# AV five tiles behind the scores, six buffers of squared scores, and low-rank factors on more partitions

**Trace summary.** How to read it: one execution, slowest core, us unless ns; L and a number is a source line. 1 busy time by engine, 2 the same in 40 slices (tenths; PEclk the granted TensorE clock), 3 DMA queues, 4 the chain that set the end, 5 groups by cost and what they waited for, 6 DMA issues and landing times.

```text
span 2138.9 us, 26841 instructions; the slowest of 8 cores (2126.6 to 2138.9 us)
## 1 busy us (share of the span) xinstructions
PE 1929.6 (90%) x8834; PEld 759.0 (35%) x8834; DVE 1042.4 (49%) x1613; ACT 855.0 (40%) x1026; POOL 448.2 (21%) x515
## 2 busy tenths in 40 slices
PE   6897987888987899999867889999999999999998
PEld 2332332222322333322222234444444444444443
DVE  2675887766689777788759731111110101020202
ACT  2464765765422466677533421212222121313130
POOL 1121221221156412222225421111010101010201
PEclk9998998999999999999978999999999999999999
DMA  8656554357466443344485465020202111110101
GB/s 130 149 135 146 155 150 131 100 128 149 122 188 181 131 112 116 114 124 128 125 222 163 133 191 169 30 69 30 70 30 59 40 50 50 50 60 20 60 10 49
DMA packets 118023, 228.35 MB, mean 107 GB/s; under 512 B 59282, under 2 KB 59538, under 8 KB 115186
## 3 DMA queue, kind: packets, MB, share of 16 engines
q1 hardware_dynamic: 109042, 195.03, 30.2%
q0 software_dynamic: 8848, 31.63, 8.7%
HBM read 182.21 MB, written 58.98 MB: 113 GB/s over the span
## 4 chain that ended last, share of the span: by engine, by line
PE 72%; DVE 10%; DMA 8%; issue 6%; POOL 2%; ACT 2%; SPq 0%; DVEq 0%; POOLq 0%; ACTq 0%
PE ps_s L924 20%; PE ps_a L976 10%; PE ps_f L976 10%; PE ps_a L718 8%; PE ps_f L341 8%; PE ps_s L674 6%; PE ps_f L365 5%; DVE a_ph L700 3%; DMA a_bc<-recscr 3%; PE ps_f L616 3%; DVE a_QO L776 2%; DMA recscr<-g_rec 2%; PE ps_f L497 2%; DMA g_den<-a_nd 1%; ACT a_ph L685 1%
## 5 line engine op out<-in xcount | busy, mean ns | idle before, releaser
L685 ACT ACTIVATE a_ph<-ps_s 128x1024 bf16<-128x1024 f32 (+1 forms) x576 | 560.7, 976 | 506.8 <-PE ps_s L674 505.4
L931 ACT ACTIVATE b_h<-ps_s,g_bfc,g_scl 128x512 bf16<-128x512 f32 x256 | 199.1, 778 | 649.1 <-PE ps_s L924 649.1
L924 PE MATMUL ps_s<-b_xT,b_Wfc 128*128 128x512 bf16 x2048 | 444.0, 379 | 0.0
L718 PE MATMUL ps_a<-a_ph,a_V 128*65 128x512 bf16 (+3 forms) x1280 | 354.0, 366 | 94.4 <-DVE a_ph L700 73.5
L700 DVE TENSOR_TENSOR a_ph<-a_ph 128x1024 bf16<-128x1024 bf16 (+1 forms) x576 | 399.9, 719 | 24.9 <-ACT a_ph L685 12.8
L341 PE MATMUL ps_f<-a_xT,a_wqk 128*128 128x512 bf16 x1024 | 307.5, 396 | 35.5 <-DMA a_xT<-xT 16.9
L692 POOL TENSOR_TENSOR a_ph<-a_ph,g_mask 128x256 bf16<-128x256 bf16 x256 | 196.4, 785 | 498.6 <-ACT a_ph L685 497.7
L981 DVE SCALAR_TENSOR_TENSOR g_x<-ps_a,g_scl,g_x 128x512 f32<-128x512 f32 x32 | 24.0, 751 | 566.1 <-PE ps_a L976 566.1
L924 PEld LDWEIGHTS ps_s<-b_xT,b_Wfc 128*128 128x128 bf16 x2048 | 200.4, 98 | 241.6 <-issue 0.2
L674 PE MATMUL ps_s<-a_QO,a_K 64*128 64x512 bf16 (+3 forms) x1280 | 226.3, 367 | 2.6 <-ACT a_QO L351 2.5
L976 PE MATMUL ps_a<-b_Wp,b_h 128*128 128x512 bf16 x1024 | 224.4, 379 | 0.0
(11 more groups left out here) (47 smaller groups left out, 937.1 us busy)
## 6 DMA issues: line engine op xcount, KB each, us to landing
a_w<-wfc SPq DMA_DIRECT2D x64, 512.0 KB, 5.7
a_w<-wpF SPq DMA_DIRECT2D x64, 512.0 KB, 4.5
a_bc<-recscr SPq DMA_DIRECT2D x64, 256.0 KB, 4.4
g_x<-x SPq DMA_DIRECT2D x32, 512.0 KB, 4.0
x1scr<-g_x SPq DMA_DIRECT2D x32, 512.0 KB, 4.0
g_x<-x1scr SPq DMA_DIRECT2D x32, 512.0 KB, 3.2
out<-g_x SPq DMA_DIRECT2D x32, 512.0 KB, 2.6
a_wqk<-wqk POOLq DMA_DIRECT2D x16, 512.0 KB, 7.4
```

The costliest lines, as they stand in the source:

```text
L685: s_read[sl] = P.op("scalar", lambda E: E.activation(dst, src, AF.Softplus, scale=HS ** -0.5), waits=[tok, ph_av[q]])
L718: tok = P.op("tensor", lambda E, c0=c0, n=n, off=off, x0=x0, hd=hd, fin=fin: E.matmul(ps_a[0:65, hd * 512 + c0: hd * 512 + c0 + n], V4[:, ...
L924: tok = P.op("tensor", lambda E, cc=cc, c0=c0: E.matmul(ps, b_Wfc[:, c0:c0 + 128], b_xT[:, (g % 2) * 4096 + cc * 512:(g % 2) * 4096 + (cc ...
L931: h_tok[(g, f)] = P.op("scalar", lambda E: E.activation(b_h[:, f * 512:(f + 1) * 512], ps, AF.Gelu, bias=g_bfc[:, f:f + 1], scale=g_scl[:, ...
```

**Starting point.**

| what | value |
|---|---|
| time, median of 3 runs | 2137.82 us (2136.74 to 2203.0) |
| profiled execution: its own time, and its span on the slowest core | 2140.47 us, 2138.9 us |
| spans of the 8 cores | 2126.6 to 2138.9 us |
| busy, share of the span: TensorE, VectorE, ScalarE, GpSimd | 90%, 49%, 40%, 21% |
| chain of work that ended last: TensorE, VectorE, DMA | 72%, 10%, 8% |
| squares of scores on VectorE (L700) | 576, the first starts at 26.2 us, the last at 1222.2 us |
| first stretch of the chain that is feed-forward matmuls alone | starts at 1267.07 us |

**Computes.**

```python
# x: 16 x 2048 x 1024, 16 heads of 64
scores = einsum('bhqd,bhkd->bhqk', q, k) * 64 ** -0.5
p = softplus(scores); p = p * p * causal
attn = p / (p.sum(-1, keepdims=True) + 1e-9)
x = layernorm(x + out_proj(einsum('bhqk,bhkd->bhqd', attn, v)))
# W is fake-quantized; A, B are the low-rank factors (rank 16), added times 2
h = gelu(x @ Wq_fc.T + b_fc + 2 * (x @ A_fc.T) @ B_fc.T)      # 1024 -> 4096
h = h @ Wq_proj.T + b_proj + 2 * (h @ A_proj.T) @ B_proj.T    # 4096 -> 1024
x = layernorm(x + h)
```

**Change tried.** AV is emitted five units behind the scores, not three, and `a_ph` has six buffers, not four. The square stays two units behind the scores. To make room, the low-rank factors in `a_lo2` and `a_lo1`, which stood on partitions 0 to 15 and 32 to 47, stand in two halves, on partitions 0 and 64 and on 32 and 96, and `a_lo2` has half as many columns; this takes two more loads, one more step of `do_lora`, and one more place in the order of the weight loads (70 for 69).

```diff
@@ -175,10 +175,10 @@
         a_wqk = at("a_wqk", 2 * 2048, BF16, R2 + 53248)
         a_wv = at("a_wv", 4096, BF16, R2 + 61440)
         a_K = at("a_K", 2 * 2048, BF16, R3)
-        a_ph = at("a_ph", 4 * 1024, BF16, R3 + 8192)
-        a_nd = at("a_nd", 2 * 1024, F32, R3 + 16384)
-        a_bc = at("a_bc", 1024, F32, R3 + 24576)
-        a_lo2 = at("a_lo2", 4096, BF16, R3 + 28672)
+        a_ph = at("a_ph", 6 * 1024, BF16, R3 + 8192)
+        a_nd = at("a_nd", 2 * 1024, F32, R3 + 20480)
+        a_bc = at("a_bc", 1024, F32, R3 + 28672)
+        a_lo2 = at("a_lo2", 2048, BF16, R3 + 32768)
         a_w = at("a_w", 3 * 1024, F32, R4)
         a_wb = at("a_wb", 2 * 1024, BF16, R4 + 12288)
         g_x = at("g_x", 4 * 1024, F32, R5)
@@ -253,10 +253,11 @@
 
         def load_late():
 
-            k_lo.append(P.dma("gpsimd", msem("afc"), lambda E: E.dma_start(
-                out=a_lo1[0:16, :], in_=d_afc)))
-            k_lo.append(P.dma("gpsimd", msem("apj"), lambda E: E.dma_start(
-                out=a_lo2[32:48, :], in_=d_apj)))
+            for h in range(2):
+                k_lo.append(P.dma("gpsimd", msem(f"afc{h}"), lambda E, h=h: E.dma_start(
+                    out=a_lo1[64 * h:64 * h + 16, :], in_=d_afc)))
+                k_lo.append(P.dma("gpsimd", msem(f"apj{h}"), lambda E, h=h: E.dma_start(
+                    out=a_lo2[64 * h + 32:64 * h + 48, :], in_=d_apj[:, h * 2048:(h + 1) * 2048])))
             k_wo.append(P.dma("gpsimd", msem("wo"), lambda E: E.dma_start(out=a_wo[:, :], in_=d_wo)))
             k_bias.append(P.dma("sync", msem("bias"), lambda E: E.dma_start(
                 out=g_bias[:, :], in_=d_bo.broadcast_to([128, C]))))
@@ -392,8 +393,9 @@
         for i in range(32):
             w_src.append((d_wpF[i * 128:(i + 1) * 128, :], 0, 128))
         for i in range(4):
-            w_src.append((d_bfcT[:, i * 1024:(i + 1) * 1024], 0, 16))
-        w_src.append((d_bpjT, 32, 16))
+            w_src.append((d_bfcT[:, i * 1024:(i + 1) * 1024], 64 * (i // 2), 16))
+        for h in range(2):
+            w_src.append((d_bpjT, 64 * h + 32, 16))
         for i in range(64):
             w_src.append(w_src[i])
         w_tok = {}
@@ -453,9 +455,11 @@
             k = 64 + i
             o = w_take(k)
             if i < 4:
-                dst, p0, c = a_lo2[0:16, i * 1024:(i + 1) * 1024], 0, 2
+                p0, c = 64 * (i // 2), 2
+                dst = a_lo2[p0:p0 + 16, (i % 2) * 1024:(i % 2 + 1) * 1024]
             else:
-                dst, p0, c = a_lo1[32:48, :], 32, 3
+                p0, c = 64 * (i - 4) + 32, 3
+                dst = a_lo1[p0:p0 + 16, :]
             t = P.op("vector", lambda E: E.tensor_scalar(
                 dst, a_w[p0:p0 + 16, o:o + 1024], g_scl[p0:p0 + 16, c:c + 1], None, ALU.mult),
                 waits=[w_tok[k], scl_tok[0]])
@@ -472,7 +476,7 @@
 
             if i >= 64:
                 return
-            k = 69 + i
+            k = 70 + i
             o = w_take(k)
             z = a_w[:, o:o + 1024]
             wz_tok[i] = P.op("vector", lambda E: E.tensor_scalar(
@@ -482,7 +486,7 @@
         def merge_half(m):
 
             i, hf = divmod(m, 2)
-            wt, sl, o = i // 32, i % 2, ((69 + i) % 3) * 1024
+            wt, sl, o = i // 32, i % 2, ((70 + i) % 3) * 1024
             if m == 0:
                 quant_round(0)
             if hf == 0 and i >= 2:
@@ -490,19 +494,21 @@
             bi, ps, free = idle_bank()
             if wt == 0:
                 cc = (i % 4) * 2 + hf
-                lt, rt = a_lo1[0:16, cc * 128:(cc + 1) * 128], a_lo2[0:16, (i // 4) * 512:(i // 4 + 1) * 512]
+                p0 = 64 * (i // 16)
+                lt, rt = a_lo1[p0:p0 + 16, cc * 128:(cc + 1) * 128], a_lo2[p0:p0 + 16, (i // 4 % 4) * 512:(i // 4 % 4 + 1) * 512]
             else:
                 f = i - 32
-                lt, rt = a_lo2[32:48, f * 128:(f + 1) * 128], a_lo1[32:48, hf * 512:(hf + 1) * 512]
+                p0, c0 = 64 * (f // 16) + 32, (f % 16) * 128
+                lt, rt = a_lo2[p0:p0 + 16, c0:c0 + 128], a_lo1[p0:p0 + 16, hf * 512:(hf + 1) * 512]
             tp = P.op("tensor", lambda E: E.matmul(ps, lt, rt, start=True, stop=True),
-                      waits=[lo_tok[0], k_lo[0], k_lo[1], free])
+                      waits=[lo_tok[0], free] + k_lo)
             z = a_w[:, o + hf * 512:o + (hf + 1) * 512]
             tb = P.op("vector", lambda E: E.scalar_tensor_tensor(
                 a_wb[:, sl * 1024 + hf * 512: sl * 1024 + (hf + 1) * 512],
                 z, MAGIC, ps, ALU.subtract, ALU.add), waits=[tp, wz_tok[i], wb_st[sl]])
             bank_free[bi] = tb
             if hf == 1:
-                w_free[(69 + i) % 3] = tb
+                w_free[(70 + i) % 3] = tb
                 dst = d_wfcb[i // 4, :, (i % 4) * 1024:(i % 4 + 1) * 1024] if wt == 0 else d_wpb[i - 32, :, :]
 
                 def store():
@@ -632,7 +638,7 @@
         proj_pe = [None]
 
 
-        ph_av = [None] * 4
+        ph_av = [None] * 6
         s_read = [None, None]
         mk_tok = {}
         sq_tok = {}
@@ -679,7 +685,7 @@
                     w = ()
             sc_pe[gp] = tok
             n = u_cols(u)
-            q = u % 4
+            q = u % 6
             src = ps_s[:, sl * 1024:(sl + 1) * 1024].rearrange("p (h n) -> p h n", h=2)[:, :, 0:n]
             dst = a_ph[:, q * 1024:(q + 1) * 1024].rearrange("p (h n) -> p h n", h=2)[:, :, 0:n]
             s_read[sl] = P.op("scalar", lambda E: E.activation(
@@ -695,7 +701,7 @@
 
         def emit_square(u):
             s, pr, j, i, last, pieces = seq_units[u]
-            n, q = u_cols(u), u % 4
+            n, q = u_cols(u), u % 6
             ph = a_ph[:, q * 1024:(q + 1) * 1024].rearrange("p (h n) -> p h n", h=2)
             sq_tok[u] = P.op("vector", lambda E: E.tensor_tensor(
                 ph[:, :, 0:n], ph[:, :, 0:n], ph[:, :, 0:n], ALU.mult), waits=[mk_tok[u]])
@@ -831,7 +837,7 @@
                 if gp == 4:
                     spread.append(ch_do(("scale",), do_scale))
                     spread += [ch_do(("pad", i), lambda: None) for i in range(3)]
-                    spread += [ch_do(("lora", i), lambda i=i: do_lora(i)) for i in range(5)]
+                    spread += [ch_do(("lora", i), lambda i=i: do_lora(i)) for i in range(6)]
             mg["want"] = {5: 10, 6: 10, 7: 24, 9: 14, 10: 14, 11: 14, 12: 14, 13: 14, 14: 14}.get(gp, 0)
             mg["took"] = mg["seen"] = 0
             if gp in (0, 8, 14) or pr == 7:
@@ -885,7 +891,7 @@
         NU = len(seq_units)
         wins = [min(e[0] * NP + e[1], 14) for e in seq_units]
         cols_left = 0
-        for u in range(NU + 3):
+        for u in range(NU + 5):
             if u < NU:
                 gp = wins[u]
                 if u == 0 or wins[u - 1] != gp:
@@ -903,13 +909,13 @@
                 left = sum(c.left for c in chains) + mg["want"] - mg["took"]
                 carry = pump(carry + left * u_cols(u) / cols_left)
                 cols_left -= u_cols(u)
-            if u >= 3:
-                emit_av(u - 3)
+            if u >= 5:
+                emit_av(u - 5)
         assert mg["done"] == 128 and all(c.key[0] == "proj" for c in chains)
 
 
         for fb in range(4, FB):
-            load_wfc(fb, [ph_av[(NU - 1) % 4]])
+            load_wfc(fb, [ph_av[(NU - 1) % 6]])
         fc_free = [s_read[0], s_read[0], s_read[1], s_read[1]]
         pj_bank = [ps_a[:, 0:512], ps_a[:, 512:1024], ps_f[:, 0:512], ps_f[:, 512:1024]]
         h_tok = {}
```

**Outcome.** The edit saved 1.4% of the run time.

| | before | after |
|---|---|---|
| median of the runs | 2140.69 us | 2111.44 us (2109.41 to 2113.63) |
| ratio, 95% interval | | 0.986 [0.984, 0.988] |
| profiled execution: its time, span of the slowest core | 2140.47, 2138.9 us | 2110.13, 2108.6 us |
| spans of the 8 cores | 2126.6 to 2138.9 us | 2083.9 to 2108.6 us |
| first stretch of feed-forward matmuls alone, slowest core | from 1267.07 us | from 1236.62 us |

The change made the kernel 1.4% faster, 29 us. All of it lies in the attention stage: from the start of the feed-forward matmuls to the end it is 871.8 us before (2138.9 - 1267.07) and 872.0 us after (2108.6 - 1236.62).

The account below looks back on a forecast made before the run. TensorE was taken to bound the attention stage. The sum 45 - 20 + 10 - 2 gave 33 us less, rounded up to 36 for looser cross-waits: 2102 us, between 2070 and 2138 us.

Parts of the forecast that it names:

- 40 to 50 us of the 73.5 us of waits for squares would go.: Attention stage: with AV two units later, 40 to 50 us of TensorE's 73.5 us of waits for squares vanish.
- The longest such wait: Attention stage: AV's longest wait for squares, 13.8 us, would keep about 9.6 us.
- They lie on the path, since TensorE waits for nothing else then.: Attention stage: the 40 to 50 us saved at the squares count as time, as TensorE has no other wait then.
- 20 us come back.: Attention stage: 20 us taken off the gain for busy VectorE, evictions still holding TensorE, and later normalizations.
- the crowded stretch from 600 to 700 us: VectorE is 89.26 us busy of 100 there; a longer delay adds no throughput; part of the 20 us taken off.
- other evictions: Evictions behind a blocked VectorE still hold TensorE; part of the 20 us taken off, with no size of its own.
- the output projection waiting longer for normalizations: Last normalizations come two units later, which may add 4 us to each of 3 waits; part of the 20 us.
- its case for no gain at all (2140 us): Long AV waits become PSUM eviction waits behind blocked VectorE, normalizations hold the output projection longer: 2140 us; no separate chance given.
- 10 us from the clock.: Shorter gaps raise the granted clock, 0.90 and 0.88 from 300 to 500 us: 10 us gained.
- 2 us for the folded factors.: One more small VectorE step and loads for the folded low-rank factors: about 2 us lost.
- 3 us more for cross-waits that loosen.: Gain rounded up from 33 to 36 us for TensorE's and VectorE's waits on each other that loosen.

**Why the prediction was right in its time, and wrong in one step.**

The waits in this part are TensorE's, as means over the 8 cores of a profiled execution, unless a core or another engine is named; each ratio is to the kernel before.

**The main cause.** VectorE works in order, and halts again and again in front of loads: for the broadcast reciprocals alone 46.0 us before and 40.3 us after, in the mean over the cores. One such halt, of 13.45 us, held TensorE for 13.82 us, since AV stood only three units behind the scores and lacked its squares. Before, VectorE and TensorE also held each other: VectorE waited 91.5 us for low-rank matmuls that TensorE had yet to reach. With AV five behind, the waits of AV for squares fell from 72.6 to 17.1 us. The distance alone does this: with the buffers and the folded factors kept and AV put back to three behind, the kernel took 2147.13 us, ratio 1.0024, and VectorE's wait for the low-rank matmuls, 51.6 us with the change, was 91.6 us again. But most of that saving did not stay. The waits of AV for the eviction of its own PSUM banks rose from 12.2 to 51.2 us, so that AV waits 68.3 us in all, 16.5 us less than the 84.8 us of before.

**Where the expected gain went.** The eviction of a group is emitted with the AV of its last unit, and the next group's AV needs it one unit later, whatever the distance from the scores is. Three behind, TensorE is held at the squares and hardly meets it; further behind, TensorE gets ahead of VectorE, and meets VectorE's lateness there. The runs bear this reading out:

| AV behind the scores | second half evicted by | waits for squares, us | for evictions, us | sum, us | ratio |
|---|---|---|---|---|---|
| 3 (before) | VectorE | 72.6 | 12.2 | 84.8 | 1 |
| 4 | VectorE | 34.8 | 52.6 | 87.4 | 1.0009 |
| 5 (the change) | VectorE | 17.1 | 51.2 | 68.3 | 0.986 |
| 3 | ScalarE | 79.1 | 2.8 | 81.9 | 0.9956 |
| 4 | ScalarE | 39.1 | 9.5 | 48.6 | 0.9831 |
| 5 | ScalarE | 24.9 | 6.7 | 31.5 | 0.9722 |

With the square two units behind the scores, as in all six kernels of the table, the waits for the eviction on VectorE rise by some 40 us once, as soon as AV stands further off; that cancels the first unit of distance, and only the second is left as gain. With the eviction on ScalarE each unit of distance brings 1.1 to 1.3%. That this is not just the 44 us of work taken from VectorE (64 x 0.68 us) is shown by the same edit three behind, which brings 7.7 us (0.4%); five behind it brings 1.4% more than the change alone (0.986 to 0.9722).

**40 to 50 us of the 73.5 us of waits for squares would go.** Right in kind, and too little: 55.5 us went (72.6 to 17.1). The longest such wait, forecast at 9.6 us, was 7.3 us on the slowest core. It was 13.8 us before on the slowest core of then.

**"They lie on the path, since TensorE waits for nothing else then."** This is the step that failed. TensorE had nothing else to wait for because the squares held it; once they did not, the eviction did, 39 us more of it (12.2 to 51.2). That is why 55.5 us less of waiting for squares left AV only 16.5 us less of waiting in all.

**20 us come back.** Mis-sized, and for the larger part misplaced. It was put on the crowded stretch from 600 to 700 us, on other evictions and on the output projection waiting longer for normalizations. That last wait fell, from 17.0 to 13.2 us. Of the other evictions, those that hold up the output projection cost 8 us more (27.7 to 35.6), as was feared. But most of what came back was the 39 us of AV's own eviction, which the forecast had only in its case for no gain at all (2140 us), where the long AV waits turn into waits for PSUM evictions behind the same VectorE. With AV four behind, that case is what happened: 2144.25 us.

**10 us from the clock.** About right. Over the cores whose trace is complete the same 8834 matmuls took 12.6 us less in the mean (16.8 us between the slowest core of before and that of after). The mean granted clock rose from about 0.965 to 0.972 over all cores. The halt of 13.82 us shows how: the granted clock was 1.00 ahead of it and 0.50 behind it, where 10 matmuls filled 4 us and not 20, so TensorE paid for the idle time and then again for matmuls at the lower level. The Trainium skill, in TensorE: Matmul & The Clock Gate, Part 1 (the HAM clock gate), says that the throttled level is the default and that activity releases it; this trace agrees, with 0.50 right behind the halt and 0.96 over the 9 us of matmuls that follow.

**2 us for the folded factors.** Somewhat too small: the kernel with all of the change but the distance took about 5 us more than before (0.24% of 2143 us), for the folding, the loads and the two buffers together.

**3 us more for cross-waits that loosen.** They did loosen: VectorE's wait for the low-rank matmuls fell by 40 us (91.5 to 51.6). VectorE is not the bottleneck, and no run shows what this was worth in time.

The time came out at 2111.4 us, where 2102 us was forecast, with the range 2070 to 2138 us: more was saved at the squares than forecast, and more was lost at the eviction. That it came so near is in part luck: 10 us too little at the squares made up for half of the 19 us too little that was taken off, and the wait that the sum left out cost 39 us, more than the whole gain of 29 us.

**A theory that fell.** It seemed that the slack between a square and its AV counts. With the square put four behind and AV still five, so that one unit lies between them as before, the kernel took 2109.87 us, as fast as the change; AV then waited 44.4 us for squares and 31.0 us for evictions. The distance from the scores to AV counts as a whole; that VectorE uses it on either side, to be late or to have run ahead, is the likely reason and was not shown by itself. With AV four behind, moving the square from two to three only exchanged the waits (squares 34.8 to 67.3 us, VectorE's evictions 43.0 to 17.6 us), at the same time (2144.02 us). So where TensorE meets a late VectorE depends also on where the square stands.

**What stays open.** VectorE's halts were shortened only in part: with the normalization's multiply three ticks later and AV three behind, VectorE's waits for the broadcast fell to 20.1 us on the slowest core (51.1 before) and the kernel took 2122.15 us, ratio 0.9896, with 59.6 us of waits for squares left. How much of the rest is weight loads, denominators, low-rank matmuls or bursts of VectorE's own work was not separated.

**What to carry to other kernels.**

When an engine that works in order is late in bursts, list everything the bottleneck takes from it, not only the operand it waits for now. More distance and more buffers help one of these hand-overs; the others, above all the freeing of PSUM banks, keep the distance that the program order gives them, and one of them can become the new wait, as the eviction did here (12.2 to 51.2 us). Add up the waits for all the hand-overs, as means over the cores: that sum puts the six kernels of the table in the order of their ratios (neighbours such as 84.8 and 87.4 us differ by no more than the noise), while a single wait that halved (four behind, the squares, 72.6 to 34.8 us) meant nothing. The sum is a guide and not a price: the change took 16.5 us off it and 36 us off the mean span, and with the square moved as well it ranks less exactly (75.4 us at a ratio of 0.9842 with AV five behind, 94.3 us at 1.0 with AV four behind).

**What the runs showed of the hardware.**

The same program does not take the same time on all cores, and the slowest core is not always the same: in the four timed runs after the change it was core 7, 5, 6 and 1. In the profiled executions the spans lie 24.7 us apart after (2083.9 to 2108.6 us) and 12.3 us before (2126.6 to 2138.9). Over more runs the two kernels differ less: 22.7 to 29.9 us in the four after, and 7.9 to 26.1 us, 16 in the mean, in the 33 of the kernel before that the ratios of the experiments count. The mean span fell by 36 us (2131.3 to 2095.3), the slowest by 30, so a comparison of the slowest cores alone shows less than the change did.

```profile
core 0: 2083.9 us, clock 0.971
...
core 7: 2108.6 us, clock 0.968
```

Its halts are not equally long on all cores: after the change VectorE's longest halt for a broadcast is 12.1 us on core 7 and 6.2 us on core 3. That this sets the cores apart was not tried; with the second half of AV evicted by ScalarE as well, AV five behind, they lay only 15.2 to 17.6 us apart in the three runs that its ratio counts.
